# Query tokens loaded with features on partitions, and the first layer norm's transposes dropped

## The diff under test

The host hands over `x` a second time, with features on partitions (`x_t`). The moments of each half (means and reciprocal deviations) are still made from rows; TensorE turns them with one small transpose into eight rows, ScalarE copies these to `moment_rows`, one DMA writes them to DRAM, and another spreads them over all 128 partitions. VectorE then subtracts the means from half one of `x_t` and multiplies by the scales, GpSimd does the same for half two. The 32 transposes of the first layer norm go. Loads of `wd_t` and their checks come in another order.

```diff
-    ring = kv_order + [("mask flag",)] + [("z", 0, j) for j in range(TILES)] + [("q", 0, e) for e in range(DC)]
-    ring += [("z", 1, j) for j in range(TILES)] + [("q", 1, e) for e in range(DC)] + [("weight flag",)]
+    ring = kv_order + [("mask flag",)] + [("q", u, e) for u in range(UNITS) for e in range(DC)] + [("weight flag",)]
...
+        spread_in = [mask_rows[:, MASK_T * S:MASK_T * S + 2 * NT], bias_kv[:, :]]
+        means, scales = ([spread_in[u].rearrange("p (j s n) -> p s j n", j=TILES, s=2)[:, n] for u in range(UNITS)] for n in range(2))
...
@@ -335,9 +340,31 @@
                 sp.wait_ge(ctx1_split, t // 2 + 1)
                 sp.wait_ge(wq_split, t // 2 + 1)
                 sp.dma_start(rows[:, t, :], x[t * P:(t + 1) * P, :]).then_inc(x_loaded[t], 16)
+            def load_x_t(u):
+                sp.dma_start(raw[:, :, :], x_t[:, u * NT:(u + 1) * NT].rearrange("(c p) n -> p c n", p=P)).then_inc(x_t_loaded[u], 16)
+
+            sp.wait_ge(first_split, 3 * DC)
+            load_x_t(0)
             for m in range(MASK_SLOTS, MASK_LOADS):
                 sp.wait_ge(mask_checked, m - MASK_SLOTS + 1)
                 load_mask(m)
+
+            def spread_moments(u):
+
+                sp.wait_ge(moments_kept, u + 1)
+                sp.dma_start(spread[u:u + 1, :].rearrange("o (r p) -> (o r) p", p=P), moment_rows[0:2 * TILES, :]) \
+                    .then_inc(moments_out[u], 16)
+                sp.wait_ge(moments_out[u], 16)
+                if u == 0:
+                    sp.wait_ge(mask_checked, 2)
+                else:
+                    sp.wait_ge(staged_kv, 2 * KT)
+                sp.dma_start(spread_in[u], spread[u:u + 1, :].to_broadcast([P, 2 * NT])).then_inc(spread_loaded[u], 16)
+
+            spread_moments(0)
+            spread_moments(1)
+            sp.wait_ge(scaled_split, DC)
+            load_x_t(1)
...
+
+            def load_down(n):
+                pool.wait_ge(mask_checked, MASK_LOADS if n + MASK_SLOTS < MASK_LOADS else n + 1)
+                pool.dma_start(ffn_down[:, n * DOWN_C:(n + 1) * DOWN_C, :],
+                               wd_t[n * DOWN_C * P:(n + 1) * DOWN_C * P, :].rearrange("(c p) n -> p c n", p=P)) \
+                    .then_inc(down_loaded[n], 16)
+
+            def centre_scale():
+                pool.wait_ge(spread_loaded[1], 16)
+                pool.wait_ge(x_t_loaded[1], 16)
+                for c in range(DC):
+                    pool.tensor_tensor(by_tile(raw[:, c, :]), by_tile(raw[:, c, :]), means[1], ALU.subtract).then_inc(centred, 1)
+                for c in range(DC):
+                    pool.wait_ge(centred, DC + c + 1)
+                    pool.tensor_tensor(by_tile(raw[:, c, :]), by_tile(raw[:, c, :]), scales[1], ALU.mult).then_inc(scaled, 1)
...
                 load_gate_up(n)
-            for n in DOWN_ORDER:
-                pool.wait_ge(mask_checked, MASK_LOADS if n + MASK_SLOTS < MASK_LOADS else n + 1)
-                pool.dma_start(ffn_down[:, n * DOWN_C:(n + 1) * DOWN_C, :],
-                               wd_t[n * DOWN_C * P:(n + 1) * DOWN_C * P, :].rearrange("(c p) n -> p c n", p=P)) \
-                    .then_inc(down_loaded[n], 16)
+            load_down(2)
+            load_down(0)
             pool.wait_ge(group_ready, ready_count(("v", KT - 1)))
             for n in gate_up_order[len(EARLY):]:
                 load_gate_up(n)
+            pool.wait_ge(scaled, DC)
+            load_down(1)
+            centre_scale()
...
+            def scaled_part(u, c):
+                act.wait_ge(scaled, u * DC + c + 1)
+                if u:
+                    act.wait_ge(group_ready, ready_count(("q", u - 1, DC - 1)))
+                nc.scalar.activation(z_hi[:, c, :], raw[:, c, :], copy).then_inc(scaled_hi, 1)
...
+            nc.scalar.activation(spare, eps[:, 0:1], ACT.Sqrt)
+            def keep_moments(u):
+                act.wait_ge(moments_turned, u + 1)
+                if u:
+                    act.wait_ge(moments_out[u - 1], 16)
+                nc.scalar.activation(moment_rows[0:2 * TILES, :], bank[1][0:2 * TILES, 0:P], copy).then_inc(moments_kept, 1)
+
             for i in range(len(kv_pairs)):
+                if i == 4:
+                    square_root(0)
+                if i == 5:
+                    keep_moments(0)
+                if i == 6:
+                    square_root(1)
                 keys_values(i)
                 if i == 3:
                     check_mask(0)
                     check_mask(1)
                 if i == 4:
-                    square_root(0)
                     check_mask(2)
                 if i == 5:
                     check_mask(3)
-                if i == 6:
-                    square_root(1)
-            for j in range(TILES):
-                z_part(0, j)
+            keep_moments(1)
+            for c in range(DC):
+                scaled_part(0, c)
...
             def attention(masked):
-                for j in range(TILES):
-                    z_part(1, j)
+                for c in range(DC):
+                    scaled_part(1, c)
...
+                if ln >= UNITS:
+                    dve.wait_ge(moments_kept, b + 1)
...
+            def invert(ln):
+                mv = moments[ln % UNITS]
+                dve.wait_ge(std_done, ln + 1)
+                nc.vector.reciprocal(mv[:, :, 1], mv[:, :, 1]).then_inc(rstd_done, 1)
+
+            def centre():
+                dve.wait_ge(spread_loaded[0], 16)
+                dve.wait_ge(x_t_loaded[0], 16)
+                for c in range(DC):
+                    nc.vector.tensor_tensor(by_tile(raw[:, c, :]), by_tile(raw[:, c, :]), means[0], ALU.subtract).then_inc(centred, 1)
+
+            def scale():
+                for c in range(DC):
+                    dve.wait_ge(centred, c + 1)
+                    nc.vector.tensor_tensor(by_tile(raw[:, c, :]), by_tile(raw[:, c, :]), scales[0], ALU.mult).then_inc(scaled, 1)
+
+            def scaled_part(u, c):
+                dve.wait_ge(scaled_hi, u * DC + c + 1)
+                nc.vector.tensor_tensor(z_lo[:, c, :], raw[:, c, :], z_hi[:, c, :].bitcast(f32), ALU.subtract).then_inc(scaled_split, 1)
...
@@ -769,40 +852,40 @@
                 kv_lo_part(i)
             stage(4)
             norm_scale(0)
+            invert(0)
             kv_lo_part(4)
             stage(5)
-            for j in range(TILES):
-                normalise(0, j)
             kv_lo_part(5)
             stage(6)
             norm_scale(1)
             stage(7)
-            kv_lo_part(6)
             dve.wait_ge(mask_checked, MASK_LOADS)
             dve.wait_ge(flags_cleared, 1)
             largest(0, mask_sums.bitcast(i32))
-            check_down(1)
+            invert(1)
+            centre()
+            kv_lo_part(6)
+            scale()
             kv_lo_part(7)
-            check_down(2)
             dve.wait_ge(consts_ready, 2)
             nc.vector.tensor_scalar(tg_ffn[:, :], tg[:, 1:2], DEQUANT, DEQUANT, ALU.mult, ALU.mult).then_inc(tg_ready, 1)
             set_flag(0, ("mask flag",), 0.0)
-            for j in range(TILES):
-                z_part(0, j)
+            for c in range(DC):
+                scaled_part(0, c)
+            check_down(2)
             for e in range(DC):
                 dve.wait_ge(kv_hi_done, e + 1)
                 nc.vector.tensor_tensor(kv_lo[:, e, :], acc[e][:, :], kv_hi[:, e, :].bitcast(f32), ALU.subtract) \
                     .then_inc(acc_free, 1)
-            for j in range(TILES):
-                normalise(1, j)
+            check_down(0)
             for e in range(DC):
                 query(0, e)
                 check_gate_up(e)
-            check_down(0)
+            check_down(1)
 
             def attention(masked):
-                for j in range(TILES):
-                    z_part(1, j)
+                for c in range(DC):
+                    scaled_part(1, c)
...
 
             def free_bank(name):
                 n = place[name]
+                if name in (("v", 6), ("q", 0, 0)):
+                    pe.wait_ge(moments_kept, 1 if name[0] == "v" else 2)
...
+
+            def turn_moments(u):
+
+                dst = bank[1]
+                pe.wait_ge(staged_kv, staged_count((("v", 4), ("v", 6))[u]))
+                pe.wait_ge(rstd_done, u + 1)
+                nc.tensor.transpose(dst[0:2 * TILES, 0:P], moments[u][:, :, :].rearrange("p j s -> p (j s)"), identity) \
+                    .then_inc(moments_turned, 1)
...
                 for c in range(DC):
+                    if e == 0:
+                        pe.wait_ge(scaled_split, u * DC + c + 1)
                     last = three_pass(dst[:, :], wq_hi[:, c, cols], wq_lo[:, c, cols], z_hi[:, c, :], z_lo[:, c, :],
                                       c == 0, c == DC - 1)
...
-                    if e in (0, 1):
-                        turn(u + 1, 2 * e)
-                        turn(u + 1, 2 * e + 1)
+                    if u == 1 and e in (0, 1):
```

(40 more changed lines are left out.)

## The computation

```python
qp = relu(layernorm(x) @ Wq + bias_q)         # x: (8, 1024, 512), one element per core
kp = relu(ctx @ Wk + bias_k)
vp = relu(ctx @ Wv + bias_v)
logits = relu(qp @ kp.T) / sqrt(512) + mask    # the mask is zero here
x = x + tanh(g_xattn) * relu(logits @ vp)
z = layernorm(x)
h = silu(z @ wg.T / 127) * (z @ wu.T / 127)    # hidden size 1536
x = x + tanh(g_ffn) * (h @ wd.T / 127)
```

## Where the time went without the edit

| | |
|---|---|
| time, median of three | 249.01 us |
| profiled execution, its own time | 249.87 us |
| span of its slowest core, and of all cores | 248.1 us, 245.6 to 248.1 us |
| granted clock, all cores | 1.0 |
| busy: PE / DVE / ACT / POOL | 97% / 68% / 46% / 25% |
| chain that ended last | 96% PE, 2% DMA |
| PE's waits in all: start-up, later | 3.7 us, 0.3 us |
| transposes L1070 | 48, 65.5 to 117.2 us |
| product of keys and values ends, first query begins | 75.49 us |
| queries of half two begin / attention of half two begins | 99.07 us / 109.98 us |
| POOL L399, four subtractions of 512 columns | 6.38 us |
| DVE, one operation of 512 columns | 0.68 us |
| DMA to land: bias broadcast 512 KB / mask 1 MB | 9.0 us / 8.8 us |

### Profiler output for the unedited kernel

One profiled execution on the slowest core, in us unless ns is written; L12 is line 12 of the kernel. 1 busy time (PEld: TensorE's weight loads), 2 busy tenths in 40 slices (PEclk: granted clock), 3 DMA queues, 4 the chain that ended last, 5 costly groups with the idle time before them and its releaser, 6 DMA issues.

```text
span 248.1 us, 3049 instructions; the slowest of 8 cores (245.6 to 248.1 us)
## 1 busy us (share of the span) xinstructions
PE 241.3 (97%) x1100; PEld 199.7 (80%) x1100; DVE 167.9 (68%) x267; ACT 115.2 (46%) x198; POOL 60.9 (25%) x77
## 2 busy tenths in 40 slices
PE   4999999999999999999999999999999999999995
PEld 2788888888888888888788888888888888888885
DVE  3666795757948899994582989798898799023111
ACT  3556354742324434362474697567577576000000
POOL 0209002105000000029950000857869200000000
DMA  6999986997992000000000000000000890004121
GB/s 172 295 389 346 302 283 149 358 261 186 337 317 96 5 3 0 0 3 1 9 0 1 0 3 0 1 0 3 0 0 0 233 278 0 0 3 169 42 82 45
DMA packets 9944, 27.11 MB, mean 109 GB/s; under 512 B 816, under 2 KB 1200, under 8 KB 9920
## 3 DMA queue, kind: packets, MB, share of 16 engines
q0 software_dynamic: 4512, 13.18, 17.9%
q1 hardware_dynamic: 5408, 13.63, 17.1%
HBM read 24.71 MB, written 2.10 MB: 108 GB/s over the span
## 4 chain that ended last, share of the span: by engine, by line
PE 96%; DMA 2%; DVE 0%; issue 0%; SPq 0%
PE banks L1179 8%; PE banks L1180 8%; PE acc L1180 7%; PE acc L1179 7%; PE acc L1024 6%; PE acc L1022 6%; PE acc L1023 6%; PE banks L1024 6%; PE banks L1023 6%; PE banks L1022 6%; PE banks L1257 4%; PE banks L1256 4%; PE acc L1257 3%; PE acc L1256 3%; PE banks L1070 2%; PE banks L1120 2%
## 5 line engine op out<-in xcount | busy, mean ns | idle before, releaser
L423 POOL TENSOR_TENSOR query_w<-gate_up 128x256 fp32r<-128x256 f32 x6 | 6.6, 1126 | 80.4 <-PE banks L1076 49.4
L1257 PE MATMUL banks<-gate_up,value_hidden 128*128 128x512 f32 x48 | 18.7, 389 | 0.0
L690 DVE TENSOR_REDUCE small<-gate_up 128x1 f32<-128x1536 f32 x8 | 13.8, 1741 | 0.0
L471 ACT ACTIVATE key_query<-staged 128x512 fp32r<-128x512 f32 x8 | 4.9, 632 | 18.9 <-PE acc L1024 14.0
L885 DVE SCALAR_TENSOR_TENSOR rows<-acc,small,rows 128x512 f32<-128x512 f32 (+1 forms) x4 | 2.7, 685 | 15.6 <-PE acc L1257 13.4
L1022 PE MATMUL acc<-shared,key_query 128*128 128x512 f32 x32 | 12.9, 404 | 0.0
L475 ACT ACTIVATE turned<-banks 128x512 fp32r<-128x512 f32 x12 | 6.5, 596 | 13.5 <-PE banks L1070 13.5
L1022 PE MATMUL acc<-value_hidden,key_query 128*128 128x512 f32 x32 | 12.6, 395 | 0.0
L1179 PE MATMUL acc<-turned,gate_up 128*128 128x512 f32 x32 | 12.5, 392 | 0.0
L1024 PE MATMUL acc<-shared,key_query 128*128 128x512 f32 x32 | 12.5, 391 | 0.0
L1024 PE MATMUL acc<-value_hidden,key_query 128*128 128x512 f32 x32 | 12.5, 390 | 0.0
(11 more groups left out here) (204 smaller groups left out, 724.0 us busy)
## 6 DMA issues: line engine op xcount, KB each, us to landing
mask_rows<-mask_t_dram SPq DMA_DIRECT2D x4, 1024.0 KB, 8.8
gate_up<-wu_t_dram POOLq DMA_DIRECT2D x4, 768.0 KB, 12.8
ffn_down<-wd_t_dram POOLq DMA_DIRECT2D x3, 1024.0 KB, 8.4
gate_up<-wg_t_dram POOLq DMA_DIRECT2D x4, 768.0 KB, 10.7
gate_up<-wd_t_dram POOLq DMA_DIRECT2D x4, 768.0 KB, 9.8
rows<-second_in_dram SPq DMA_DIRECT2D x4, 512.0 KB, 7.6
rows<-x_dram SPq DMA_DIRECT2D x8, 256.0 KB, 12.7
out_dram<-rows SPq DMA_DIRECT2D x7, 256.0 KB, 2.1
```

The source lines that it names most:

```text
L423: pool.tensor_tensor(s1[w], a21[w], a22[w], ALU.add).then_inc(sums_ready, 1)
L690: nc.vector.tensor_reduce(weight_max[:, DOWN_LOADS + i:DOWN_LOADS + i + 1], gate_up_piece(gate_up_order[i])[1].bitcast(f32), AX.X, ALU.max ...
L1257: last = mm(tile[:, :], hid_lo(b, c)[:, cols], down_again[c], start=False, stop=(c == HC - 1))
```

## Expected

TensorE, busy 97% of the span, was taken to bound the kernel: 249.0 - 3.5 (transposes dropped) + 0.2 (transposes added) + 0.8 (value tile stop) + 0.5 (half two) = 247.0 us, range 245.7 to 249.0.

## On the chip

Change in run time: +2.4%.

The changed kernel takes 255.5 us (median of six runs) against 249.03 us before: a ratio of 1.0237, with a 95% interval of 1.0208 to 1.0267. The profiled execution took 255.98 us; its slowest core, core 7, has a span of 254.1 us, the others 249.3 to 252.9 us. Before, the slowest core had 248.1 us.

A forecast was written before the change was run, and what follows sets the result against it.

The forecast's parts named there:

- dropping 32 transposes: TensorE, first layer norm: eight transposes cost 0.87 us, so removing all 32 saves 3.5 us.
- two small ones: TensorE: two added small transposes of the moments cost about 0.2 us together.
- The forecast stop at the value tile: Value tile v6 waits from about 46.5 us until ScalarE clears its bank at about 47.3 us: about 0.8 us.
- Half one had time: Broadcast lands by 55 to 60 us, VectorE needs eight operations of about 0.65 us, first query due near 74 us.
- The length of half two's path: GpSimd from near 80 us, split ends near 94 to 95, first part of second queries near 107 to 108 us.
- GpSimd starts near 80 us: Half two: moments kept near 67 us, then store, broadcast and 1 MB of features in turn, so GpSimd starts near 80.
- The allowance of 0.5 us for half two: First part of second queries comes near 107 to 108 us, second attention wants it near 107: 0.5 us allowed.
- The way to slower that I named: Moments' store and loads queue behind weight loads, GpSimd starts at 86 us, TensorE held some 6 us: about 252 us; slower 0.10.

## Afterwards

### Why the prediction was wrong

**The main cause.** Half two's features land late. GpSimd, which centres and scales them, could start only at 86.1 to 89.6 us, and on every core TensorE was released at the weight flag (the transpose ahead of the second attention) 25.2 us after that. On the slowest core this transpose started at 114.81 us, 4.9 us later than on the slowest core before (109.95 us), and the half clock behind it cost about 1.2 us more: together the 6.0 us by which the spans differ. With one 1 MB weight load left out, GpSimd started at 83.6 to 84.6 us and the kernel took 251.8 us instead of 255.5; with the second half's features left out as well it took 247.7 us, below the 249.3 us measured for the kernel before beside it. With the features held back until the branch, GpSimd started at 89.4 to 93.1 us and the kernel took 259.8 us, though most cores stopped less at the branch.

**What was right.** I forecast that dropping 32 transposes saves TensorE 3.5 us and that two small ones cost 0.2 us; with both loads left out, PE was busy for 237.7 us instead of 241.3. The forecast stop at the value tile that writes the bank of the turned moments was there, 0.4 us on the slowest core instead of 0.8. Half one had time, as said: its broadcast landed 7.1 us after its issue at 49.14 us, and the first query began at 74.04 us without a wait. The length of half two's path was also about right: I put some 27 to 28 us between GpSimd's start and the first part of the second queries, and that part was ready after 25.0 us on the slowest core, with the flag's transpose behind it at 25.2 us on all eight cores.

**The step that failed: GpSimd starts near 80 us.** It started at 86.1 to 89.6 us. I had let the store of the moments, their broadcast and the load of the features follow one another from 67 us on, but the sum was wrong: the 9.0 us of a broadcast and the 8.8 us of a 1 MB load in the profile before end at 84.8 us, and that with the store at nothing. On the slowest core the store of 4 KB took 5.8 us, from 66.2 to 72.0 us, and from the broadcast's issue to GpSimd's start lay 17.6 us, about what the two prices make one behind the other. The sharing of the DMA engines with the weights is part of it: these 14.9 to 17.6 us on the eight cores fell to about 12 us with one 1 MB weight load left out. The allowance of 0.5 us for half two became a stop of 2.7 us on the slowest core, and it was no longer only because TensorE had by then lost some 5 us at the branch. The way to slower that I named, the moments' store and loads held up by the weight loads with a start at 86 us and about 252 us, is the mechanism that happened, with a later start and without the half clock in its price; I had given slower a chance of 0.10.

**The term that was missing: the branch.** Before, TensorE ran from the last query into the first attention without a gap, so I counted nothing there. In the changed kernel it stopped there for 2.1 to 3.7 us. The stop does not show in the time of the changed kernel: on every core TensorE still waited 1.3 to 3.7 us at the flag afterwards, and with one weight load left out the stop at the branch went and the one at the flag grew to 2.7 to 3.6 us. It shows once the features are no longer late: with them left out, the core that stopped longest at the branch, for 2.1 us, was the slowest, at 247.5 us. A packet of the instruction queue goes before the first attention in both kernels: before, on the slowest core, it passed at 83.25 us through idle engines, and the last query ended after 86 us; in the changed kernel it passed at 86.0 us on the slowest core and TensorE stood until 88.74 us. When the old kernel was given two 2 MB copies at that moment, it stopped there for 8.7 to 11.7 us and took 264.7 us, so the stop needs no change of the program. The Trainium skill, in "Runtime: NRT & Kernel Launch", section "Instruction fetch mechanics", says that a taken branch whose target is outside the window already fetched forces a DMA fetch before execution goes on. The traces fit this: wherever TensorE waited at the branch, it went on 2.5 to 3.6 us after that packet, however late the packet came.

**The price of a stop can be more than its length.** Behind the flag's transpose the granted clock was at the lower level, 1.2 GHz, for 2 to 3.5 us on three of the eight cores, and these are the three slowest; I had no term for that. It does not follow every stop: one of these three had no slow stretch behind its 2.3 us at the branch, and with one weight load left out two cores waited 2.7 and 3.5 us at the flag and none came after it.

The profile does not say whose instructions the packet carries, or where in the queues it waited; the fit of its times and the deep queue in the old kernel speak for it. A kernel without the branch, and one with the features in a buffer of their own and loaded early, were not tried.

### What to carry to other kernels

Before moving work from an engine to the DMA queues, look at what else is in flight at the time: take the duration of a transfer from a stretch as full as the new one will be, chain the transfers as they will really follow, with none of them at nothing, and add the chain up. A branch in the program is a hidden reader of the DMA queues; keep them short where the busiest engine takes one. And of two stops of the busy engine the later one can hide the earlier: see where the chain that ended last runs before a stop is given a price. Here a path of 25 to 28 us from GpSimd to the flag decided in every version of the changed kernel where TensorE waited at the flag, and without the first stop the second one grew.

### What the runs showed of the hardware

A 4 KB store to DRAM took 5.76 us with the engines full (busy share 1.05 from 66.2 to 72 us), when a store of 256 KB at the end of the kernel before takes 2.1 us. Two loads in flight at about 150 GB/s left the branch almost alone (stops of at most 0.8 us), a deep queue of DRAM copies stopped it for up to 11.7 us, though these copies moved no more than 113 to 242 GB/s from 75 to 95 us, and the changed kernel with its shorter stop moved 249 to 288. So the stop does not go by the rate. The copies went in packets of 64 KB (32 packets for 2.1 MB) and in bursts; whether the depth of the queue or the size of its packets made the stop so long was not varied.
